# Sort pass of a graph network: steps of 5 tiles instead of 6, code rows without gaps, and two VectorE operands moved to PSUM

## The chip, the cores and the metric

The kernel runs on one core of a Trainium2 chip. The metric is the device time of one execution in microseconds. Engines are called as in the profile: PE (TensorE), PEld (its weight loads), DVE (VectorE), ACT (ScalarE), POOL (GpSimd) and SP (SyncE, which here only issues DMAs). A `q` behind an engine's name means its instruction queue: register, semaphore and DMA-issuing instructions.

## The reference, cut to what matters

Four graph layers run over the same 412,500 edges between 12,500 nodes, each with 16 features. Edges come sorted by their target `dst`. Every layer gathers the features of `src`, forms a message per edge and sums the messages by `dst`.

```
for layer in (gru, edge-network, relational twice, sheaf):
    message[e] = f(x[src[e]], x[dst[e]], type[e], attr[e])
    x = layernorm(x + g(segment_sum(message, dst), x))
```

None of this is touched here. The change is in a pass of the kernel's own ahead of the layers: it sorts the edges by block of 128 target nodes and, within it, by group of 320 source nodes, and writes them as records and as 0/1 selection matrices that the layers then read.

## The kernel before, in words

The edges lie in 3,328 tiles of 128. The 98 blocks of target nodes are taken in 25 quads of Q = 4 blocks; each block's edges lie in 33 to 35 tiles (22 in the last), as the ids of the reference give. A quad is worked in steps, and each step takes C tiles of each of its 4 blocks. With C = 6 that makes 6 steps a quad and 150 in all, rounded up to 152 by steps of padding, because POOL's loop goes by RING = 8.

One step (names as in the code and the profile):

- SP loads the edge attributes into one of the 8 places of `sort_ring` (`load_attrs`, L585), 4 DMAs a step, and waits for them before the next step.
- ACT copies the other fields into the ring (`copy_fields`, L712) and makes the keys of the step AHEAD = 3 later (`make_keys`, L704).
- DVE compares keys pairwise (`sort_same`) and with the numbers 0 to 39 (`sort_hot`, L844). PE counts per key by matmul into `ps_count`. DVE adds the running counts to `sort_cum` and `sort_base`, multiplies `sort_hot` by `sort_cum` into `sort_before` (L866), reduces it to a rank (L872), and turns ranks into row numbers `sort_idx` (L889). `sort_idx` of a step is written while the next step is ranked.
- POOL scatters the step's records with 4 x C indirect DMAs of 128 rows (L688), each with an index column of `sort_idx`. At its first group of four, a step's DMAs count up `scattered`, on which the reuse of the ring's places hangs.

Behind a quad n + 1's ranking, DVE turns the sorted records of quad n into matrices. `read_codes` transposes two code rows per record, SP writes them to DRAM (`keep_codes`, L598) and reads them back broadcast to all partitions (`rows_dst`, L606; `rows_code` in thirds, L613). `build` compares them with constants: L954 for the target side, 9 instructions of L963 for the source side. ACT makes a third matrix from the same codes (`select`, L741 and L755). SP stores the result.

The orders are written by hand. SP: attributes of quad n + 1, then records, codes, rows and stores of quad n. DVE: ranks of n + 1, codes of n, build of its first block, the last `sort_idx` of n + 1, three more builds. ACT: fields and keys of n + 1, then `select` of n. Records of quad n are read only when POOL has begun quad n + 1.

Of the kernel before, what the change touches and what calls it, by code (L numbers as in the profile page):

```python
# [17 lines left out]
F16, F8, I16 = mybir.dt.float16, mybir.dt.float8e4, mybir.dt.int16  # L18
ALU = mybir.AluOpType
# [3 lines left out]
P = 128  # L23
N_NODES = 12500
N_EDGES = 412500
D = 16
# [11 lines left out]
Q = 4  # L38
QUADS = -(-BLOCKS // Q)
C = 6  # L40
RING = 8
AHEAD = 3
HOT_RING = 4
CODE_W = 96
# [30 lines left out]
SIXTH = 1366  # L75
assert all((n >> 1) * SIXTH >> 12 == n // C for n in range(TILES + C))
# [80 lines left out]
def load_and_constants(nc, m, e, a, tables, rec, spills):  # L157

    with ExitStack() as ctx:
# [41 lines left out]
        with nc.Block() as block:  # L201
# [145 lines left out]
            def _(dve):  # L347
# [60 lines left out]
                link(v.tensor_scalar(span_i[:, 2:3], span_i[:, 2:3], 1, None, ALU.arith_shift_right))  # L408
                link(v.tensor_scalar(span_i[:, 2:3], span_i[:, 2:3], SIXTH, None, ALU.mult))
                link(v.tensor_scalar(span_i[:, 2:3], span_i[:, 2:3], 12, None, ALU.arith_shift_right))  # L410
# [64 lines left out]
def sort_pass(nc, m, e, attr, rec, stream, tail, scr):  # L475

    with ExitStack() as ctx:
# [12 lines left out]
        cum = sb("cum", [P, Q, NT])  # L490
# [13 lines left out]
        rows_code = sb("rows_code", [P, NT, PITCH], F16)  # L504
# [8 lines left out]
        ps_total = ps_count[:, :, Q * NT:2 * Q * NT]  # L513
        ps_late_all = pb("ps_late", [P, 512])
# [21 lines left out]
        READY = 6 + C + Q  # L536
# [34 lines left out]
        with nc.Block() as block:  # L571
            @block.sync
            def _(sp):
# [19 lines left out]
                def keep_codes(b, q):  # L593
                    sp.wait_ge(codes_made, b + 1)
                    sp.sem_inc(sp_passed, 1)
                    for k in range(4):
                        at = slice(32 * k, 32 * k + 32)
                        sp.dma_start(scr[q][:, at].rearrange("(k r) s -> r k s", r=32),  # L598
                                     codes_t[at, q, :].rearrange("r (k s) -> r k s", s=32)).then_inc(scr_in[q], 16)

                def spread_dst(n, b, q):
                    sp.wait_ge(scr_in[q], n * 64 + 64)
# [3 lines left out]
                    sp.dma_start(rows_dst[:, :, :], scr[q][0:NT, :].partition_broadcast(P)).then_inc(dst_in, 16)  # L606

                def spread_codes(b, q):
                    for w in range(3):
                        sp.wait_ge(codes_used, b * 3 + w + 1)  # L610
                        sp.sem_inc(sp_passed, 1)
                        js = third(w)
                        sp.dma_start(rows_code[:, js, :], scr[q][NT + js.start:NT + js.stop, :].partition_broadcast(P))\  # L613
                            .then_inc(code_in[w], 16)
# [30 lines left out]
                for q in range(Q):  # L645
                    sp.dma_start(scr[q][:, :], rows_dst[0:CODE_W, 0, :]).then_inc(scr_zeroed, 16)
# [24 lines left out]
            def _(pool):  # L671
                _, end = all_steps(pool)
                with pool.Fori(0, end, RING) as u:
                    for s in range(RING):
# [6 lines left out]
                        for c in range(C):  # L681
                            pool.wait_ge(landed[c & 1], u * (16 * Q * C // 2) + (s * C // 2 + c // 2) * (16 * Q))
                            if c == 1:
                                pool.sem_inc(scattered, 1)
                            else:
                                pool.sem_inc(passed, 1)
                            for q in range(Q):
                                nc.gpsimd.indirect_dma_start(  # L688
                                    out=rec[q], out_offset=bass.IndirectOffsetOnAxis(ap=idx[:, s, q, c:c + 1], axis=0),
                                    in_=ring[:, s, q, c, :], in_offset=None).then_inc(landed[c & 1], 16)  # L690
# [115 lines left out]
            def _(dve):  # L806
# [5 lines left out]
                v.memset(late_base[:, :], float(SLOTS + P * NT)).then_inc(ring_made, 1)  # L812
                v.memset(zero_rec[:, :], 0.0).then_inc(ring_made, 1)
                for c in range(C):
                    v.tensor_scalar(earlier[:, c, :], m.iota[:, 0:C], float(c), None, ALU.is_lt).then_inc(ring_made, 1)
                for k in range(2):
                    v.tensor_scalar(trash.rearrange("p q (c k) -> p k q c", k=2)[:, k, :, :],
                                    m.trash_row[:, :].unsqueeze(2).to_broadcast([P, Q, C // 2]), float(k * P + P * NT), None,
                                    ALU.add).then_inc(ring_made, 1)
# [16 lines left out]
                def find(a):  # L836
# [9 lines left out]
                                    m.iota[:, 0:NT].unsqueeze(1).to_broadcast(shape), ALU.is_equal).then_inc(hot_made, 1)  # L846
# [83 lines left out]
                def read_codes(n, b, q):  # L930
# [4 lines left out]
                    v.tensor_copy(codes[:, q, NT:2 * NT], recb[:, q, :, D + 1:D + 2].squeeze(2)).then_inc(codes_step, 1)  # L935
# [5 lines left out]
                def build(b, q, h):  # L941
# [16 lines left out]
                    for w in range(3):  # L958
# [3 lines left out]
                        for k in range(SPREAD):  # L962
                            last = v.tensor_scalar(hot3[:, js, k, :], rows_code[:, js, 0:P], m.code_of[:, k:k + 1], None, ALU.is_equal,  # L963
                                                   saturate=False)
                        if w == 2:
                            last = v.tensor_scalar(now[:, (HOTS - 1) * P:HOTS * P], rows_code[:, SELF, 0:P], m.code_of[:, 0:1], None,
# [1498 lines left out]
def gnn_kernel(nc, a, out):  # L2465
# [4 lines left out]
    rec = [dram(f"rec{q}", (TRASH + 2 * P, RW)) for q in range(Q)]  # L2470
    scr = [dram(f"scr{q}", (CODE_W, PITCH), F16) for q in range(Q)]
# [3 lines left out]
    with ExitStack() as ctx:  # L2475
        m = memory(nc, ctx)
        with ExitStack() as edges:
# [4 lines left out]
            sort_pass(nc, m, e, a["attr"], rec, stream, tail, scr)  # L2482
# [49 lines left out]
```

## Time and profile before

| | |
|---|---|
| median of 3 runs | 16323.36 us (16316.02 to 16350.39) |
| the profiled execution | 16398.43 us |
| its span | 16396.7 us |
| PE / PEld busy | 59% / 48% |
| DVE busy | 71% |
| ACT busy | 47% |
| POOL busy | 52% |

Shares are means over the whole span. The sort pass is the stretch in which POOL issues L688, and it is read by itself. Busy time of POOL on L688 is that of the instruction alone; the transfer lands later, 7.8 us from issue in the median.

### The profile page before, as it was taken

What the parts mean: (1) busy time and instruction counts of PE and PEld (TensorE: products, weight loads), DVE (VectorE), ACT (ScalarE), POOL (GpSimd) and SP (SyncE); (2) the same over time, 40 slices, a digit from 0 to 9 for tenths busy, and PEclk for the clock granted to TensorE, in tenths of its full rate; (3) what the DMA queues carried; (4) which work ended last, traced back from release to release, by engine and by line L of the source; (5) the groups of instructions that cost most, each with busy time, mean ns of one, the idle gap of its engine ahead of it and who ended that gap; (6) DMA issues with size and microseconds to landing.
All of it is one profiled execution on the core that took longest, in us unless ns stands there. A gap on an engine that the chain in (4) does not pass through costs nothing. (4 is left out here: it accounts for less than half of the span.)

```text
span 16396.7 us, 428525 instructions
## 1 busy us (share of the span) xinstructions
PE 9712.6 (59%) x142367; PEld 7843.8 (48%) x142367; DVE 11642.3 (71%) x22487; ACT 7738.6 (47%) x18097; POOL 8508.9 (52%) x8427
## 2 busy tenths in 40 slices
PE   1000000000000007887999997897996999999998
PEld 0000000000000005666888885665665888888887
DVE  4344454554444457887888887887887999999998
ACT  2233233333332345664666664665663555555554
POOL 1677667766666668991111117998992111111111
PEclk8555555555555559998999998999998999999998
DMA  8243344443343456772222226776773223233222
GB/s 216 78 133 108 108 138 134 142 133 106 110 129 95 125 163 190 219 220 96 104 110 104 109 105 182 225 225 190 225 225 79 84 83 84 83 86 84 84 83 69
DMA packets 1827907, 2159.88 MB, mean 132 GB/s; under 512 B 1047305, under 2 KB 1485147, under 8 KB 1789883
## 3 DMA queue, kind: packets, MB, share of 16 engines
q1 hardware_dynamic: 1704605, 2116.25, 43.1%
q0 software_dynamic: 120960, 41.13, 1.5%
q14 instruction: 242, 1.98, 0.0%
q10 hardware_dynamic: 2078, 0.15, 0.0%
q8 instruction: 22, 0.36, 0.0%
HBM read 1705.51 MB, written 451.28 MB: 132 GB/s over the span
## 5 line engine op out<-in xcount | busy, mean ns | idle before, releaser
L688 POOL DMA_INDIRECT rec<-sort_ring,sort_idx x3648 | 3956.8, 1085 | 2191.7 <-issue 1536.2
L1366 DVE TENSOR_TENSOR e_full<-e_feats,e_masks 128x1280 bf16<-128x1280 bf16 x3537 | 2789.5, 850 | 237.6 <-ACT e_feats L1323 199.7
L741 ACT ACTIVATE sort_apart<-iota,sort_codes 128x128 bf16<-128x128 f32 x3920 | 1198.0, 388 | 2740.6 <-DVE sort_codes_t L939 1395.6
L1266 PE MATMUL e_acc<-e_full,e_sel 128*128 128x384 bf16 (+1 forms) x11760 | 2119.4, 327 | 358.1 <-DVE e_full L1366 358.1
L783 PE MATMUL sort_ps_count<-sort_hot,upper_b 128*128 (+1 forms) x918 | 150.1, 324 | 3609.3 <-DVE sort_hot L844 2757.8
L1518 PE MATMUL e_acc<-e_outer,e_sel 128*128 128x272 f32 x7840 | 1895.8, 397 | 3.9 <-DVE e_outer L1613 3.9
L1321 ACT CAST e_masks<-e_kind 128x1280 bf16<-128x1280 fp8e4 x1179 | 1482.5, 1257 | 775.8 <-DVE e_full L1366 735.4
L783 PEld LDWEIGHTS sort_ps_count<-sort_hot,upper_b 128*128 128x128 bf16 x918 | 95.6, 105 | 3640.9 <-issue 3468.8
L1233 POOL TENSOR_SCALAR e_lo<-iota_b,e_src_lo 128x128 bf16<-128x128 bf16 x1470 | 1702.5, 1158 | 0.0
L1518 PEld LDWEIGHTS e_acc<-e_outer,e_sel 128*128 128x128 f32 x7840 | 1459.1, 190 | 280.3 <-issue 4.1
L1266 PEld LDWEIGHTS e_acc<-e_full,e_sel 128*128 128x128 fp8e4 x11760 | 1060.6, 97 | 1021.2 <-issue 384.3
L1232 POOL TENSOR_SCALAR e_hi<-iota_b,e_src_hi 128x98 bf16<-128x98 bf16 x1470 | 1517.5, 1032 | 59.8 <-POOL e_src_lo L1228 59.8
L2067 POOL TENSOR_TENSOR sheaf_rest<-sheaf_msg 128x256 f32<-128x256 f32 x491 | 345.3, 703 | 1884.4 <-ACT sheaf_msg L2107 1884.4
L1613 DVE TENSOR_TENSOR e_outer<-e_recb,e_feats 128x2720 f32<-128x2720 f32 x393 | 1173.1, 2985 | 0.0
L2088 ACT CAST sheaf_xt<-sheaf_ps_xt 102x512 bf16<-102x512 f32 x981 | 574.1, 585 | 1133.5 <-PE sheaf_ps_xt L2162 1115.7
L790 PE MATMUL sort_ps_late<-sort_late,upper_b 128*128 128x28 bf16 x150 | 30.8, 206 | 1801.6 <-issue 1056.4
L1253 PEld LDWEIGHTS e_got<-own,e_hot 128*128 128x128 fp8e4 x34578 | 1027.6, 96 | 104.4 <-issue 19.9
L1253 PE MATMUL e_got<-own,e_hot 128*128 128x48 bf16 x34578 | 1063.2, 183 | 14.9 <-issue 13.2
L2189 PE MATMUL sheaf_ps_v<-w3v,sheaf_hid 128*128 128x32 f32 x7840 | 1059.1, 280 | 0.0
L1482 POOL CAST e_src_hi<-src_hi 128x18 f32 x98 | 41.7, 425 | 1945.1 <-ACT e_ends L1569 1940.6
L2061 POOL TENSOR_TENSOR sheaf_msg<-sheaf_rest,sheaf_msg 128x256 bf16<-128x256 f32 x492 | 385.7, 784 | 1224.0 <-ACT sheaf_msg L2111 1224.0
L2213 PE MATMUL sheaf_by_src<-sheaf_msg,sheaf_hot_t 128*128 128x16 bf16 x33939 | 1005.8, 169 | 0.0
(456 smaller groups left out, 23978.3 us busy)
## 6 DMA issues: line engine op xcount, KB each, us to landing
e_hot<-stream SPq DMA_DIRECT2D x888, 480.0 KB, 3.7
stream<-sort_made SPq DMA_DIRECT2D x98, 2568.0 KB
e_sel<-stream SPq DMA_DIRECT2D x1176, 160.0 KB, 2.4
e_st<-stream SPq DMA_DIRECT2D x99, 1888.0 KB, 7.3
sheaf_gather<-stream SPq DMA_DIRECT2D x393, 384.0 KB, 3.1
e_hot<-stream SPq DMA_DIRECT2D x294, 448.0 KB, 3.5
sort_rows_dst<-scr SPq DMA_DIRECT2D x98, 1300.0 KB
sort_rows_code<-scr SPq DMA_DIRECT2D x196, 422.5 KB
```

What stands on the lines that cost most here:

```text
L688: nc.gpsimd.indirect_dma_start(out=rec[q], out_offset=bass.IndirectOffsetOnAxis(ap=idx[:, s, q, c:c + 1], axis=0), in_=ring[:, s, q, c, :] ...
L741: last = nc.scalar.activation(apart[:, k & 1, j, :], m.iota[:, :], ACT.Abs, bias=codes[:, q, at:at + 1], scale=-1.0)
L1232: g.tensor_scalar(hi1[h][:, n, :], m.iota_b[:, 0:BLOCKS], src_hi[:, h, n:n + 1], None, ALU.is_equal)
L1233: last = g.tensor_scalar(lo1[h][:, n, :], m.iota_b[:, :], src_lo[:, h, n:n + 1], None, ALU.is_equal)
L1253: last = mm(got[q & 1][:, n * 3 * D:(n + 1) * 3 * D], now[:, at * P:(at + 1) * P], rows, start=k == 0, stop=k == spread - 1)
L1266: last = mm(acc[h][:, 0:cols_all], now[:, n * P:(n + 1) * P], full[q & 1][:, n, :], start=j == 0, stop=j == NT - 1)
L1321: nc.scalar.copy(masks[q & 1][:, :, :, :], kinds.unsqueeze(3).to_broadcast([P, BATCH, TYPES, D]))
L1366: last = v.tensor_tensor(full[q & 1][:, :, 0:cols].rearrange("p j (t k f) -> p j t k f", t=TYPES, k=3)[:, :, :, k, :], feats[q & 1][:, :, ...
L1518: last = mm(acc[h][:, 0:cols], sel[q & 1][:, n, :], outer[q & 1][:, n, :], start=j == 0, stop=j == NT - 1)
L1613: v.tensor_tensor(outer[q & 1][:, :, :].rearrange("p j (w f) -> p j w f", f=D), recb[h][:, js, 0:AW].unsqueeze(3).to_broadcast(shape), fea ...
L2189: last = mm(ps_v[:, at:at + 2 * D], hid[s & 1][:, c * P:(c + 1) * P], m.w3v[:, :], start=False, stop=True, skip_group_check=True)
L2213: last = mm(src_sums((5 * j >> 1) + r), now_t[:, c, r * P:(r + 1) * P], parts[:, p, c, 1, :], start=False, stop=False, skip_group_check=True)
```

## The change

C becomes 5: a step takes 5 tiles of each block, so 7 steps a quad, 175 in all and 176 with padding, and 20 indirect DMAs a step. Tiles that are C wide shrink with it (`sort_hot` from 960 to 800 elements). The numbers 0 to 39 (`iota`) and `sort_cum` now lie in PSUM, where `sort_hot` and `sort_before` read them as one of their two operands. CODE_W becomes 128, and each code row goes to a DRAM tensor of its own, `scr_dst` with rows of 130 and `scr_code` with rows of 128 elements, so that `keep_codes` issues two DMAs where it issued one; `rows_code` in SBUF has no gap between rows. A third spare area of 128 rows takes the records of the odd fifth tile.

```diff
-C = 6
+C = 5
+SPARE = 3
-CODE_W = 96
+CODE_W = P
...
-        cum = sb("cum", [P, Q, NT])
-        rows_code = sb("rows_code", [P, NT, PITCH], F16)
+        rows_code = sb("rows_code", [P, NT, P], F16)
+        cum = pb("cum", [P, 512])[:, 0:Q * NT].rearrange("p (q g) -> p q g", q=Q)
+        iota_all = pb("iota_all", [P, 512])
+        iota = iota_all[:, 0:NT]
...
-                        sp.dma_start(scr[q][:, at].rearrange("(k r) s -> r k s", r=32),
-                                     codes_t[at, q, :].rearrange("r (k s) -> r k s", s=32)).then_inc(scr_in[q], 16)
+                        for n, out in enumerate((scr_dst[q], scr_code[q])):
+                            cols = slice(n * CODE_W // 2, (n + 1) * CODE_W // 2)
+                            sp.dma_start(out[:, at].rearrange("(k r) s -> r k s", r=32),
+                                         codes_t[at, q, cols].rearrange("r (k s) -> r k s", s=32)).then_inc(scr_in[q], 16)
...
                         for c in range(C):
-                            pool.wait_ge(landed[c & 1], u * (16 * Q * C // 2) + (s * C // 2 + c // 2) * (16 * Q))
+                            at = s * C + c
+                            pool.wait_ge(landed[at & 1], u * (16 * Q * C // 2) + (at >> 1) * (16 * Q))
...
-                                    m.iota[:, 0:NT].unsqueeze(1).to_broadcast(shape), ALU.is_equal).then_inc(hot_made, 1)
+                                    iota.unsqueeze(1).to_broadcast(shape), ALU.is_equal).then_inc(hot_made, 1)
...
-                            last = v.tensor_scalar(hot3[:, js, k, :], rows_code[:, js, 0:P], m.code_of[:, k:k + 1], None, ALU.is_equal,
+                            last = v.tensor_scalar(hot3[:, js, k, :], rows_code[:, js, :], m.code_of[:, k:k + 1], None, ALU.is_equal,
```

On DVE, in the loop over a quad's steps, these rows stood in a step before. `REGISTER_ALU` and `ISA` are register instructions of its queue.

```order
L844 REGISTER_ALU
L844 ISA
L844 TENSOR_TENSOR sort_hot<-sort_keys,iota 128x960
L847 REGISTER_ALU
L848 TENSOR_TENSOR sort_same<-sort_same,sort_earlier 128x144
L859 REGISTER_ALU
L860 REGISTER_ALU
L860 ISA
L860 TENSOR_TENSOR sort_cum<-sort_ps_count,sort_base 128x160
```

And these stand there now, in the same place of the step.

```order
L850 REGISTER_ALU
L850 ISA
L850 TENSOR_TENSOR sort_hot<-sort_keys,sort_iota_all 128x800
L853 REGISTER_ALU
L854 TENSOR_TENSOR sort_same<-sort_same,sort_earlier 128x100
L865 REGISTER_ALU
L866 REGISTER_ALU
L866 ISA
L866 TENSOR_TENSOR sort_cum<-sort_ps_count,sort_base 128x160
```

The instructions are the same in number and order; the data ones are narrower, and the loop runs 7 times a quad instead of 6.

On SP, behind the load of a quad's records, the codes were written so (4 blocks, 4 DMAs each).

```order
L589 DMA sort_recb<-rec 128x840 x4
L598 DMA scr<-sort_codes_t 32x3x32 x4
L594 REGISTER_ALU
L598 DMA scr<-sort_codes_t 32x3x32 x4
L594 REGISTER_ALU
L598 DMA scr<-sort_codes_t 32x3x32 x4
L594 REGISTER_ALU
L598 DMA scr<-sort_codes_t 32x3x32 x4
```

Now the first block's part reads so, and the three behind it alike.

```order
L591 DMA sort_recb<-rec 128x840 x4
L602 DMA scr_dst<-sort_codes_t 32x2x32
L602 DMA scr_code<-sort_codes_t 32x2x32
L602 DMA scr_dst<-sort_codes_t 32x2x32
L602 DMA scr_code<-sort_codes_t 32x2x32
L602 DMA scr_dst<-sort_codes_t 32x2x32
L602 DMA scr_code<-sort_codes_t 32x2x32
L602 DMA scr_dst<-sort_codes_t 32x2x32
L602 DMA scr_code<-sort_codes_t 32x2x32
```

SP's queue holds 32 such DMAs a quad instead of 16, all ahead of the first load of rows.

## Rows read from the trace of the kernel before

**Rows 1.** The page's first line.

```profile
span 16396.7 us, 428525 instructions
```

**Rows 2.** Busy time by stretch: sort, rest. Columns: PE, PEld, DVE, ACT, POOL, PEclk, DMA share, GB/s.

```profile
318.00:6152.00 5834.00, 334.99 (x3552) 254.80 (x3552) 2649.24 (x4961) 1972.32 (x5564) 3956.49 (x3648) 0.50 0.39 120
6152.00:16396.70 10244.70, 9342.74 (x138643) 7566.87 (x138643) 8852.11 (x17280) 5689.95 (x12342) 4549.43 (x4760) 0.96 0.46 134
```

**Rows 3.** Groups of instructions, POOL in the sort: busy us, mean ns, idle before.

```profile
L688 POOL DMA_INDIRECT rec<-sort_ring,sort_idx x3648 | 3956.8, 1085 | 2191.7 <-issue 1536.2 <-DVE sort_idx L889 313.8 <-DMA sort_ring<-in_attr 206.3
```

**Rows 4.** Timeline of POOL while DVE ranks: start, duration in us.

```profile
3043.47 1.68 POOL L688 DMA_INDIRECT rec<-sort_ring,sort_idx  x1 [0.30 <-issue]
3045.46 1.68 POOL L688 DMA_INDIRECT rec<-sort_ring,sort_idx  x1 [0.30 <-issue]
3047.44 0.96 POOL L688 DMA_INDIRECT rec<-sort_ring,sort_idx  x1 [0.30 <-issue]
3048.71 0.97 POOL L688 DMA_INDIRECT rec<-sort_ring,sort_idx  x1 [0.30 <-issue]
```

**Rows 5.** Timeline of DVE in the same step.

```profile
3043.16 1.15 DVE L844 TENSOR_TENSOR sort_hot<-sort_keys,iota 128x960 f32 x1
3045.15 1.15 DVE L866 TENSOR_TENSOR sort_before<-sort_hot,sort_cum 128x960 f32<-128x960 f32 x1
3046.33 1.15 DVE L872 TENSOR_REDUCE sort_rank<-sort_before 128x24 f32<-128x960 f32 x1
```

**Rows 6.** Timeline of POOL while DVE builds a block.

```profile
3603.34 0.97 POOL L688 DMA_INDIRECT rec<-sort_ring,sort_idx  x1 [0.30 <-issue]
...
3609.07 1.80 POOL L688 DMA_INDIRECT rec<-sort_ring,sort_idx  x1 [0.30 <-issue]
```

**Rows 7.** Timeline of DVE in the same build.

```profile
3602.11 5.60 DVE L954 TENSOR_SCALAR sort_made<-sort_rows_dst,node 128x4992 fp8e4<-128x4992 f16 x2
3607.63 9.57 DVE L963 TENSOR_SCALAR sort_made<-sort_rows_code,code_of 128x1664 fp8e4<-128x1664 f16 x9
```

**Rows 8.** Timeline of DVE in a slow step and at the next one's start.

```profile
5102.52 0.31 DVE L841 TENSOR_TENSOR sort_same<-sort_keys 128x144 f32 x1 [7.54 <-issue]
5105.33 1.16 DVE L844 TENSOR_TENSOR sort_hot<-sort_keys,iota 128x960 f32 x1 [2.50 <-issue]
...
5157.12 0.31 DVE L841 TENSOR_TENSOR sort_same<-sort_keys 128x144 f32 x1 [8.20 <-issue]
```

**Rows 9.** Busy time by stretch in that slow step, columns as in rows 2.

```profile
5103.00:5157.30 54.30, 2.25 (x24) 1.74 (x24) 7.17 (x21) 1.20 (x4) 40.41 (x42) 0.50 0.12 15
```

**Rows 10.** Instructions of L844: queue's register instruction, ns min/median/max.

```profile
L844 DVEq ALU_OP  x150: 3/40/1395, 304.6 to 5894.9; - x150
```

**Rows 11.** Timeline of SP's queue: attribute loads and code stores of two quads.

```profile
3512.61 27.97 SPq L585 DMA_DIRECT2D sort_ring<-in_attr  x24
3553.91 22.33 SPq L598 DMA_DIRECT2D scr<-sort_codes_t  x16
3663.62 99.94 SPq L585 DMA_DIRECT2D sort_ring<-in_attr  x24
```

**Rows 12.** Busy time by stretch, from one quad's start on DVE to the next, twice.

```profile
3505.00:3654.00 149.00, 13.57 (x144) 10.36 (x144) 106.52 (x202) 79.93 (x229) 101.11 (x85) 0.50 0.58 187
3654.00:3986.00 332.00, 13.57 (x144) 10.35 (x144) 109.12 (x205) 82.44 (x236) 209.09 (x204) 0.50 0.31 92
```

**Rows 13.** Instructions of L914, one at each quad's start on DVE.

```profile
L914 DVE TENSOR_SCALAR sort_trash<-sort_trash x25: 178/179/410, 304.1 to 5856.7; 128x24 f32<-128x24 f32 x25
```

**Rows 14.** Timeline of ACT making matrices: two chunks slow, one fast.

```profile
3569.37 2.44 ACT L741 ACTIVATE sort_apart<-iota,sort_codes 128x128 bf16<-128x128 f32 x8 [5.86 <-remote]
3580.56 2.44 ACT L741 ACTIVATE sort_apart<-iota,sort_codes 128x128 bf16<-128x128 f32 x8 [6.67 <-remote]
...
3604.82 2.44 ACT L741 ACTIVATE sort_apart<-iota,sort_codes 128x128 bf16<-128x128 f32 x8
```

**Rows 15.** Instructions of L954: ns min/median/max.

```profile
L954 DVE TENSOR_SCALAR sort_made<-sort_rows_dst,node x196: 274/2954/5415, 698.4 to 6121.7; 128x4992 fp8e4<-128x4992 f16 x98, 128x128 fp8e4<-128x128 f16 x98
```

More of the change, by code:

```diff
@@ L74 @@
 EVEN = "the count is even, and the loop goes by twos"
-SIXTH = 1366
-assert all((n >> 1) * SIXTH >> 12 == n // C for n in range(TILES + C))
+FIFTH = 3277
+assert all(n * FIFTH >> 14 == n // C for n in range(TILES + C)) and (TILES + C) * FIFTH < 1 << 24
 BOUNDED = "a block's range ends with the last tile, and a step or two of pads follow"
@@ L472, in _, with sort_pass @@
                 v.memset(m.ones_b[:, :], 1.0)
-def sort_pass(nc, m, e, attr, rec, stream, tail, scr):
+def sort_pass(nc, m, e, attr, rec, stream, tail, scr_dst, scr_code):
     with ExitStack() as ctx:
@@ L535, in sort_pass @@
         LAST_BASE = float((QUADS - 1) * P * NT)
-        READY = 6 + C + Q
+        READY = 4 + 2 * C + Q
         SLACK = AHEAD - 1
@@ L612, in spread_codes @@
                         js = third(w)
-                        sp.dma_start(rows_code[:, js, :], scr[q][NT + js.start:NT + js.stop, :].partition_broadcast(P))\
+                        sp.dma_start(rows_code[:, js, :], scr_code[q][js, :].partition_broadcast(P))\
                             .then_inc(code_in[w], 16)
@@ L934, in read_codes @@
                                     None, ALU.add).then_inc(codes_step, 1)
-                    v.tensor_copy(codes[:, q, NT:2 * NT], recb[:, q, :, D + 1:D + 2].squeeze(2)).then_inc(codes_step, 1)
+                    v.tensor_copy(codes[:, q, CODE_W // 2:CODE_W // 2 + NT], recb[:, q, :, D + 1:D + 2].squeeze(2)).then_inc(codes_step, 1)
                     dve.wait_ge(codes_step, b * 3 + 2)
@@ L962, in build @@
                         for k in range(SPREAD):
-                            last = v.tensor_scalar(hot3[:, js, k, :], rows_code[:, js, 0:P], m.code_of[:, k:k + 1], None, ALU.is_equal,
+                            last = v.tensor_scalar(hot3[:, js, k, :], rows_code[:, js, :], m.code_of[:, k:k + 1], None, ALU.is_equal,
                                                    saturate=False)
                         if w == 2:
-                            last = v.tensor_scalar(now[:, (HOTS - 1) * P:HOTS * P], rows_code[:, SELF, 0:P], m.code_of[:, 0:1], None,
+                            last = v.tensor_scalar(now[:, (HOTS - 1) * P:HOTS * P], rows_code[:, SELF, :], m.code_of[:, 0:1], None,
                                                    ALU.is_equal, saturate=False)
@@ L2469, in gnn_kernel @@
     sums = [dram(f"sums{k}", (NODE_PAD + P, D)) for k in range(2)]
-    rec = [dram(f"rec{q}", (TRASH + 2 * P, RW)) for q in range(Q)]
-    scr = [dram(f"scr{q}", (CODE_W, PITCH), F16) for q in range(Q)]
+    rec = [dram(f"rec{q}", (TRASH + SPARE * P, RW)) for q in range(Q)]
+    scr_dst = [dram(f"scr_dst{q}", (CODE_W // 2, PITCH), F16) for q in range(Q)]
+    scr_code = [dram(f"scr_code{q}", (CODE_W // 2, P), F16) for q in range(Q)]
     stream = dram("stream", (BLOCKS, P, ST_CODE // 2), BF16)
@@ L2481, in gnn_kernel @@
             load_and_constants(nc, m, e, a, tables, rec, spills + sums)
-            sort_pass(nc, m, e, a["attr"], rec, stream, tail, scr)
+            sort_pass(nc, m, e, a["attr"], rec, stream, tail, scr_dst, scr_code)
         memory_after_sort(nc, ctx, m)
```

20 lines of the change are left out of this document (10 added, 10 removed).

## The prediction

> **What bounds the kernel now.** I read four views in this order: stretches, groups, timelines of single engines, durations of queue instructions. The sort takes 5834 us of the 16396.7 us span [rows 1, 2]; the 10245 us behind it hold none of the changed code, and the records that they read are the same. So the question is the sort alone. POOL has the most to do there: 3648 indirect DMAs, 3957 us busy, a mean of 1085 ns [rows 3]. Undisturbed, one takes 0.97 us and 0.30 us pass to the next [rows 4], 1.27 us in all, so 4633 us would be POOL's floor. The other 1200 us are two things: DMAs stretched by DVE, 3957 - 3648 x 0.967 = 429 us, and real waits, 5834 - 3957 - 3648 x 0.30 = 783 us, most of them for `sort_idx` and for attributes [rows 3].
>
> The stretching is seen when POOL and DVE are read side by side. Two of the DMAs of a step take 1.68 us instead of 0.97 [rows 4]; they start inside `sort_hot` and `sort_before`, which have two inputs in SBUF. The next one, under the equally long L872 with a single input, takes 0.96 [rows 5]. In a build the DMA under L954 takes 0.97, the one under L963 1.80 [rows 6, 7].
>
> The second finding is what I build on. In some stretches DVE, ACT and SP all become slow while POOL runs at full rate. A rank step, about 7.5 us when fast, takes 54.6 us from L841 to L841 [rows 8]; DVE is busy for 7.2 us of it, POOL issues 42 DMAs, so one per 1.29 us, and the DMA engines are busy for 12% [rows 9]. The time goes between data instructions, "issue" in the view. The queue's register instructions explain it: the same one takes 40 ns in the median and 1395 ns at most [rows 10], and a step has some 35 to 40 of them: 39 x 1.40 = 54.6. SP shows it too: 24 attribute loads take 28 us in one quad and 100 us in the next; 16 code stores take 22 us, 1.40 each [rows 11]. ACT waits 5.9 and 6.7 us between chunks where it otherwise waits for nothing [rows 14].
>
> What turns it on? In the fast steps POOL issues five DMAs per 7.7 us (one per 1.54), since DVE holds two of them up [rows 4]; in the slow ones one per 1.29 [rows 9]. ACT's slow chunks lie where DVE is idle, the fast one follows when L963 stretches POOL's DMAs again [rows 6, 7, 14]. I read this as: POOL at its full rate of 1.27 us for longer than some 10 us starves the three other queues; held to one per 1.5 us or slower it doesn't. Quads alternate: one takes 149 us with POOL held, the next 332 us with 204 DMAs issued [rows 12]; the mean over 24 quads is (5856.7 - 304.1) / 24 = 231 us [rows 13].
>
> **Part by part.** *Five tiles.* 7 x 20 = 140 DMAs a quad instead of 144; with padding 176 x 20 = 3520 instead of 3648: -128 x 1.27 = -163 us on POOL. DVE's step loses 160 columns in each of three instructions (-0.17 us each at 1.15 us for 960) and a little in small ones: 7.0 us when fast, but seven: 49 against 45 us a quad. Slow, a step costs the same 54.6 us, since the register instructions stay; so one more step is one more 54.6. SP has 28 attribute loads a quad for 24, at 1.2 us fast and 4.2 us slow each. On ACT one more pair of copies and keys.
>
> *Operands in PSUM.* `sort_hot` and `sort_before` have one SBUF input left, like L872, so I take the 0.71 us that each costs POOL as gone; bound on the other side: it stays. The instructions themselves: no row has this shape from PSUM; L872's 1.15 for 960 elements is the nearest, zero to 0.1 us more.
>
> The Trainium skill, "SBUF — State Buffer", section "Who interferes with whom", says that a DVE instruction with two SBUF inputs contends with a GpSimd instruction that reads SBUF, and one with at most one, outside the two-port modes, does not. By that rule alone the sum is the first rival's; the same section doubts that tensor_tensor stalls descriptor making at all, and there the trace differs: 1.68 against 0.97 us.
>
> *Code rows without gaps.* The output of L963 keeps its gaps (every third row), its input now has none. L954 is the mirror case, input with gaps and output without, 39 rows; it takes 5415 ns for 4992 columns where 128 take 274 [rows 15], 1.057 ns a column. L963, gaps on both sides, takes 9.57 / 9 = 1.06 us for 1664, half the price [rows 7]. If a mismatch of the two sides is what costs, L963 becomes 0.274 + 1536 x 1.057 ns = 1.90 us, 1.83 from start to start, nine of them 16.4 us: +6.9 us a block, 27.6 us a quad on DVE. Other bound: 9.57 stays. In return POOL is no longer held (0.97 as under L954).
>
> "VectorE: DVE Perf Modes" of the Trainium skill, section "Mode 2×_2P — use both read ports for one tensor", wants the outermost dimensions of source and destination both even, or odd and equal. Here they become 1664 and 13, so by it the fast mode is lost, which speaks against this edit; L954 agrees.
>
> *Code stores.* 16 more DMAs on SP ahead of the first row load: 16 x 0.7 = 11 us when half slow, 22 us when slow [rows 11]. DVE's first build of the quad is queued behind them, and behind that its last `sort_idx`.
>
> **The sum.** POOL's work falls to 140 x 1.27 = 178 us a quad. But all three things that held POOL below its full rate are gone, so whenever POOL has work for over 10 us the queues starve, until it runs dry. I lay out one quad from POOL's start. DVE has two steps ranked ahead; five are left. The first 10 us bring 1.3 steps; then a POOL step of 25.4 us brings 25.4 / 54.6 = 0.47 step, POOL waits some 4 us for an index, and in these DVE, now fast, does the rest: 3.7 x 29.4 = 109 us. Leg A: 119 us. Leg B, records, codes, builds: 7 us for the records, stores 32 x (0.7 to 1.4) = 22 to 45 us, 5 us for the rows, 4 x 23.2 = 93 us of builds: 127 to 150 us; POOL's last two steps run beneath it. Leg C, the next attributes and two ranks on queues that are fast because POOL is dry: 20 us. Together 266 to 289 us. Where the starving is only partial, or builds and ranks overlap better than this chain, it is nearer to 225 (178 of POOL and 47 of waits, as in the mean now). I take 266: 25 x 266 = 6650 against 5834, +816; rounded up for the first and last quads, +850. The profiled execution would be 16398 + 850 = 17248; it lies 75 us above the median of the runs shown, so the forecast for the median is 16323 + 850 = 17173, say 17170.
>
> **The rivals.** *POOL's rate is not the cause of the starving* (something in DVE's or ACT's own waits is, and POOL is fast only because DVE is). For it: both are seen together, and the trace cannot order them in every place. Against: ACT gets fast again in the middle of POOL's work, with L963. Then the gains count: -163 for fewer DMAs, -429 for the stretching, waits kept at 783: 15730. If DVE's and SP's waits shrink with them, as far as 178 us a quad: 25 x 178 = 4450, so -1384 and 14940. Chance 0.38, most of it 15400 to 16100. This one ends on the other side; it decides from where a quad falls below 231 us.
>
> *Only partly starved*: the small two-input instructions and landing waits keep POOL at one DMA per 1.4 us often enough. 225 to 237 us a quad, -150 to +150 us. Chance 0.12, evenly faster, same and slower.
>
> *Code stores and slower builds alone bound it*: POOL's waits stay with DVE, builds cost +27.6 and stores +11 a quad, the fifth tile saves 5: +34 us a quad, +840 us, by another way to my number. It is in the slower case, chance 0.5 together with the forecast.
>
> **Numbers.** Slower case 0.5: 16600 to 17800. A difference under 0.2%, 33 us, is about what a measurement of this kernel can't tell from none. Faster 0.38 + 0.04, same 0.04, slower 0.5 + 0.04. The likeliest case by itself spans 16700 to 17700 (248 to 288 us a quad). For 8 in 10 I leave out the fastest tail below 15500 and the slowest above 17700.
>
> **What would show it.** Right: POOL x3520 with nearly all DMAs at 0.97 us; L963's counterpart at 1.9 us; most rank steps near 50 us while POOL runs; POOL's waits for `sort_idx` and attributes from 783 to above 2000 us; quads no longer alternating, near 266. Wrong: queue instructions near 40 ns while POOL issues one DMA per 1.27 us for tens of us. Then the sort ends near 5200 us or less. If the counterpart of `sort_hot` still stretches DMAs to 1.6 us, PSUM did not do what the second part assumes, and starving stays as it was.

## The result, and the profile after

The changed kernel takes 17901.88 us (median of 8 runs, 17853.79 to 17921.51) against 16309.86 us (median of 8, 16252.39 to 16350.39): a ratio of 1.097, 95% interval 1.095 to 1.099. It is 1592 us slower. The direction was forecast, the size was not: 17170 us, with a range that ended at 17700.

The first line of the page of after, the POOL group of the sort, and the counterpart of the code comparison L963 with what stood in [rows 3, 7]:

```profile
span 17859.8 us, 431702 instructions
L693 POOL DMA_INDIRECT rec<-sort_ring,sort_idx x3520 | 3408.0, 968 | 4165.1 <-issue 2461.2
L969 DVE TENSOR_SCALAR sort_made<-sort_rows_code,code_of 128x1664 fp8e4<-128x1664 f16 x882 | 1643.2, 1938 | 0.0
```

POOL has 128 DMAs fewer and each is shorter (968 ns for 1085), so its busy time falls by 549 us. Its idle time grows from 2191.7 [rows 3] to 4165.1 us, by 1973. Less work on the busiest engine, a longer sort.

Where the time went is seen in the instruction that stands once at each quad's start on DVE (duration ns, first and last start in us), beside [rows 13]:

```profile
L920 DVE TENSOR_SCALAR sort_trash<-sort_trash x25: 176/177/235, 302.6 to 7250.8; 128x20 f32<-128x20 f32 x25
```

The mean quad takes (7250.8 - 302.6) / 24 = 289.5 us, where it took 231.4. That is 24 x 58.1 = 1396 us of the 1463 us between the two profiled spans; the other 67 us lie in the last quad and behind the sort. Over all kernels run here what follows the last quad's start varied from 10528 to 10700 us, so I read nothing into them.

The quads no longer alternate: from the third on they take 289 to 296 us. One of them, by stretch: the whole quad, from POOL's start until the first codes are made, codes and stores, builds. Columns as in [rows 2].

```profile
3434.00:3731.00 297.00, 13.63 (x140) 9.90 (x140) 139.93 (x227) 81.39 (x236) 135.47 (x140) 1.00 0.32 97
3447.00:3600.00 153.00, 9.75 (x100) 7.10 (x100) 31.49 (x105) 0.87 (x4) 109.10 (x113) 1.00 0.15 26
3600.00:3628.00 28.00, 0.00 (x0) 0.00 (x0) 4.22 (x18) 19.63 (x53) 6.99 (x8) 1.00 0.07 8
3628.00:3727.00 99.00, 0.00 (x0) 0.00 (x0) 91.74 (x58) 55.06 (x152) 19.35 (x20) 1.00 0.59 209
```

In the second stretch DVE is busy for 31 us of 153 and the DMA engines for 15%. POOL runs at nearly its full rate there (113 DMAs at 1.27 us are 144 us), and where it stops for long, it is DVE that it waits for. DVE's timeline in it (start, duration, and in brackets the idle time before and what ended it):

```profile
3487.12 0.18 DVE L895 TENSOR_TENSOR sort_idx<-sort_part,sort_over 128x20 f32 x1 [7.52 <-issue]
3491.32 0.18 DVE L903 TENSOR_TENSOR sort_full_rank<-sort_rank,sort_within 128x20 f32<-128x20 f32 x1 [4.02 <-issue]
...
3506.03 0.26 DVE L847 TENSOR_TENSOR sort_same<-sort_keys 128x100 f32 x1 [7.52 <-issue]
3509.52 0.99 DVE L850 TENSOR_TENSOR sort_hot<-sort_keys,sort_iota_all 128x800 f32 x1 [3.23 <-issue]
...
3531.91 0.18 DVE L895 TENSOR_TENSOR sort_idx<-sort_part,sort_over 128x20 f32 x1 [0.48 <-DVE sort_over L891]
3532.22 0.18 DVE L903 TENSOR_TENSOR sort_full_rank<-sort_rank,sort_within 128x20 f32<-128x20 f32 x1
...
3533.82 0.26 DVE L847 TENSOR_TENSOR sort_same<-sort_keys 128x100 f32 x1 [0.49 <-issue]
```

And POOL's:

```profile
3482.61 0.97 POOL L693 DMA_INDIRECT rec<-sort_ring,sort_idx  x1 [0.30 <-issue]
3485.52 0.96 POOL L693 DMA_INDIRECT rec<-sort_ring,sort_idx  x1 [1.94 <-issue]
...
3523.72 0.96 POOL L693 DMA_INDIRECT rec<-sort_ring,sort_idx  x1 [0.30 <-issue]
3533.10 0.96 POOL L693 DMA_INDIRECT rec<-sort_ring,sort_idx  x1 [8.42 <-DVE sort_idx L895]
```

From one `sort_idx` to the next DVE needs 44.8 us. From L903 to the next L847 are 14.7 us at the start of the extract and 1.6 us at its end, with the same instructions; between them POOL stood still for 8.4 us. SP is as slow: its 28 attribute loads of this quad and of the next,

```profile
3441.86 99.76 SPq L587 DMA_DIRECT2D sort_ring<-in_attr  x28
...
3737.64 116.48 SPq L587 DMA_DIRECT2D sort_ring<-in_attr  x28
```

take 3.6 and 4.2 us each. The queue's register instruction ahead of `sort_hot`, as in [rows 10]:

```profile
L850 DVEq ALU_OP  x175: 4/40/1395, 303.1 to 7381.0; - x175
```

### The profile page after: what moved, and what is told of

Read it like the earlier page. It is cut to its first block and busy times, and to the rows that moved or that the text cites. A ratio compares the mean times of both kernels' runs of the same rounds, so it can differ in the third digit from the quotient of the medians.

```text
span 17859.8 us, 431702 instructions
## 1 busy us (share of the span) xinstructions
PE 9685.2 (54%) x142261; PEld 7810.5 (44%) x142261; DVE 12392.2 (69%) x23013; ACT 7761.0 (43%) x18296; POOL 7975.6 (45%) x8299
## 5 line engine op out<-in xcount | busy, mean ns | idle before, releaser
L693 POOL DMA_INDIRECT rec<-sort_ring,sort_idx x3520 | 3408.0, 968 | 4165.1 <-issue 2461.2
L1239 POOL TENSOR_SCALAR e_lo<-iota_b,e_src_lo 128x128 bf16<-128x128 bf16 x1470 | 1788.4, 1217 | 0.0
L969 DVE TENSOR_SCALAR sort_made<-sort_rows_code,code_of 128x1664 fp8e4<-128x1664 f16 x882 | 1643.2, 1938 | 0.0
L1238 POOL TENSOR_SCALAR e_hi<-iota_b,e_src_hi 128x98 bf16<-128x98 bf16 x1470 | 1456.2, 991 | 59.8 <-POOL e_src_lo L1234 59.8
```

The costliest lines, as they stand in the source:

```text
L693: nc.gpsimd.indirect_dma_start(out=rec[q], out_offset=bass.IndirectOffsetOnAxis(ap=idx[:, s, q, c:c + 1], axis=0), in_=ring[:, s, q, c, :] ...
L969: last = v.tensor_scalar(hot3[:, js, k, :], rows_code[:, js, :], m.code_of[:, k:k + 1], None, ALU.is_equal, saturate=False)
L1238: g.tensor_scalar(hi1[h][:, n, :], m.iota_b[:, 0:BLOCKS], src_hi[:, h, n:n + 1], None, ALU.is_equal)
L1239: last = g.tensor_scalar(lo1[h][:, n, :], m.iota_b[:, :], src_lo[:, h, n:n + 1], None, ALU.is_equal)
```

## The experiments

Theory: POOL issuing an indirect DMA every 1.27 us for long slows every register and semaphore instruction of DVE, ACT and SP, and the change took away what had held POOL back. Rivals: these instructions are slow for another reason, and the parts of the change cost what they cost by themselves (a step more, longer builds, more stores).

Two numbers beside the times are counted in the traces. **Slow queue instructions** are DVE's register and semaphore instructions that take over 0.5 us, between the start of the first quad and that of the last (before 1358 of 7141, after 2456 of 8077). The 48 register loads from memory (`TENSOR_LOAD`) are left out, since some 20 of them take over 0.5 us with POOL held or not (23 in the changed kernel, 22 in e5_hold_long). **Slow rank steps** are those of over 20 us from L850's start to L911's end (before 39 of 150, after 69 of 175). The 49 of some expectations goes by a lower limit.

A third view cuts the mean of 21 quads, the third to the 23rd, into stretches, in us. "Ranks" is from the quad's start on DVE to the first code store, "stores" from there to the last one, "rows" from there until DVE begins the builds, "builds" the four builds. What is missing to the quad is the step to the next one, 2 to 3 us.

| kernel | ranks | stores | rows | builds | quad |
|---|---|---|---|---|---|
| before | 124.0 | 22.6 | 8.3 | 69.7 | 227.0 |
| e1_c5 | 145.7 | 17.4 | 8.3 | 68.3 | 242.2 |
| e2_psum | 140.0 | 24.0 | 8.8 | 70.8 | 246.1 |
| e3_code | 84.2 | 43.0 | 9.1 | 105.4 | 243.8 |
| e6_c5_psum | 160.4 | 16.7 | 7.8 | 65.7 | 253.1 |
| after | 159.9 | 30.4 | 6.5 | 93.9 | 293.4 |
| e10_hold_256 | 99.7 | 15.2 | 7.0 | 94.1 | 218.5 |

So of the 66 us that a quad grows by the whole change, 36 lie in the ranks, 8 in the stores and 24 in the builds. The hold of e10_hold_256 takes 60 us off the ranks, 15 off the stores and nothing off the builds.

### Each part alone

**e1_c5**, five tiles a step and what belongs to it:

```diff
-C = 6
+C = 5
+SPARE = 3
-READY = 6 + C + Q
+READY = 4 + 2 * C + Q
-                            pool.wait_ge(landed[c & 1], u * (16 * Q * C // 2) + (s * C // 2 + c // 2) * (16 * Q))
+                            at = s * C + c
+                            pool.wait_ge(landed[at & 1], u * (16 * Q * C // 2) + (at >> 1) * (16 * Q))
```

> The kernel before with five tiles a step alone; operands and code rows as before. Theory (POOL issuing one DMA per 1.27 us for long starves the queues of DVE, ACT and SP): the two-input instructions still hold two of some five DMAs of a fast step, L963 still holds those of the builds, so quads go on alternating. 128 DMAs fewer give up to -163 us; one step more per quad costs 7 us fast and 54.6 us when starved, about one in three is, so 25 x 20 = +500 us at most if slow stretches are bound by DVE's steps, nothing if they are bound by POOL. I expect 16150 to 16500 us. Rival (the step is what costs, with its 35 to 40 register instructions, and the other two parts are innocent): most of the 1592 us shows here, above 17000 us.

Measured: 16694.4 us against 16312.77 (1.024, interval 1.018 to 1.030), +382 us. That lies above my range and below the rival's. 46 of 175 rank steps are slow, 1930 of 8077 queue instructions, and from the third on quads take 219 to 263 us instead of alternating. The mean quad is 241.8 us against 231.4, so the step more costs more than I gave it, and the 128 DMAs fewer don't pay for it. Nor does this part leave the holding of POOL as it was: the two-input instructions are narrower, and the DMAs that start within them take 1.39 and 1.47 us in the median, where they took 1.58 and 1.68. How much of the +382 us is the step and how much is this, no run separates.

**e2_psum**, operands in PSUM:

```diff
-        cum = sb("cum", [P, Q, NT])
+        cum = pb("cum", [P, 512])[:, 0:Q * NT].rearrange("p (q g) -> p q g", q=Q)
+        iota_all = pb("iota_all", [P, 512])
+        iota = iota_all[:, 0:NT]
-                                    m.iota[:, 0:NT].unsqueeze(1).to_broadcast(shape), ALU.is_equal).then_inc(hot_made, 1)
+                                    iota.unsqueeze(1).to_broadcast(shape), ALU.is_equal).then_inc(hot_made, 1)
```

> The kernel before with iota and the running counts in PSUM alone. Theory: in the ranks nothing holds POOL any more, its DMAs there go from 1.68 to 0.97 us, so nearly every rank step is starved (above 40 us), while L963 still holds POOL in the builds. By the legs of the changed kernel's quad (157 us from POOL's start to the code stores, 124 us of stores and builds, 16 us to the next start) with six steps instead of seven, 11 to 20 us less of stores and 27.6 us less of builds: about 250 us a quad against 231, so +475 us, 16500 to 17100 us. Rival (less contention is less time, starving has another cause): -429 us of stretch go, 15800 to 16000 us.

Measured: 16782.13 us (1.0285, 1.0228 to 1.0342), +469 us. Its groups of POOL and of one of the two instructions that were changed:

```profile
L690 POOL DMA_INDIRECT rec<-sort_ring,sort_idx x3648 | 3795.3, 1040 | 2685.7 <-issue 1551.9 <-DMA sort_ring<-in_attr 516.0 <-DVE sort_idx L892 330.7
L847 DVE TENSOR_TENSOR sort_hot<-sort_keys,sort_iota_all 128x960 f32 (+1 forms) x151 | 173.6, 1150 | 137.7 <-issue 137.7
```

The instructions last as long as before (1150 ns), the DMAs that start within them take 0.97 us, POOL's DMAs are 45 ns shorter in the mean, and POOL idles 494 us more. An edit whose only effect on POOL's and DVE's own instructions is less contention makes the kernel 2.9% slower; the rival's sign is wrong. The time lies in my range, but the picture behind it was too strong: I wanted nearly every rank step slow, and 54 of 150 are (39 before), with 2064 of 7141 slow queue instructions.

**e3_code**, code rows without gaps:

```diff
-CODE_W = 96
+CODE_W = P
-        rows_code = sb("rows_code", [P, NT, PITCH], F16)
+        rows_code = sb("rows_code", [P, NT, P], F16)
-                        sp.dma_start(scr[q][:, at].rearrange("(k r) s -> r k s", r=32),
-                                     codes_t[at, q, :].rearrange("r (k s) -> r k s", s=32)).then_inc(scr_in[q], 16)
+                        for n, out in enumerate((scr_dst[q], scr_code[q])):
+                            cols = slice(n * CODE_W // 2, (n + 1) * CODE_W // 2)
+                            sp.dma_start(out[:, at].rearrange("(k r) s -> r k s", r=32),
+                                         codes_t[at, q, cols].rearrange("r (k s) -> r k s", s=32)).then_inc(scr_in[q], 16)
```

> The kernel before with ungapped code rows alone, with the 16 additional code stores a quad. Theory: the counterpart of L963 takes 1.94 us instead of 1.06 and no longer holds POOL: +7.9 us a block, 27 to 31 us a quad, +11 to +20 us for stores, and POOL is at full rate through the builds, so ranks that run beneath or after them are starved: quads of 260 to 290 us, +700 to +1400 us, 17000 to 17700 us. Rival (only the longer builds count, where DVE is bound): half of the quads, those of 149 us, lengthen by 47 us, +590 us at most, 16500 to 16900 us, and the number of starved rank steps stays near 49.

Measured: 16709.03 us (1.0239, 1.0182 to 1.0296), +396 us: my number was missed, the rival's met, though it wanted 49 slow rank steps and there are 3. DVE's groups of the row comparison and of `sort_hot`:

```profile
L956 DVE TENSOR_SCALAR sort_made<-sort_rows_dst,node 128x4992 fp8e4<-128x4992 f16 x196 | 551.2, 2854 | 1354.4 <-DMA sort_rows_dst<-scr_dst 742.0 <-issue 612.3
...
L846 DVE TENSOR_TENSOR sort_hot<-sort_keys,iota 128x960 f32 (+1 forms) x152 | 175.1, 1152 | 7.6 <-issue 7.6
```

The ranks, where two-input instructions still hold POOL, are fast (7.6 us of issue in all), and take 84 us a quad for 124; only 245 of DVE's 7141 queue instructions are slow. POOL now issues its DMAs at 0.97 us each under the builds, and SP is slow beside it: a store takes 43.0 / 32 = 1.3 us. But the 16 stores of the kernel before took 22.6 / 16 = 1.4 us each, so what is new is their number, +20 us a quad. The builds take 36 us more, of which 36 x 0.80 = 29 us are the longer code comparisons alone. DVE idles 1354 us ahead of the row comparison (before 580), 742 of them put down to the rows' DMA. I had expected ranks and builds both to be starved. This part thus costs mainly what it costs by itself, stores at the starved price and longer builds, and saves in the ranks most of what it costs there.

**e6_c5_psum**, the changed kernel without the code part (the code and store lines of e3_code taken back):

> The changed kernel without the code part: five tiles and operands in PSUM, code rows with gaps, one scratch tensor, 16 stores. Alone the two gave +382 and +469 us, the code part +396 us, in sum 1247 of the 1592 us. Theory: with the ranks free of holds in both, the code part here costs what DVE's builds and SP's stores lengthen (27.6 + 7 to 20 us of a quad of 289.5 us), since DVE is on the path all through the quad: 242 to 255 us a quad, 16650 to 17050 us. Rival (the parts simply add up): 16313 + 382 + 469 = 17160 us.

Measured: 16858.26 us (1.0374, 1.0325 to 1.0423), some 300 us below the sum of the two parts (16310 + 382 + 469); 59 slow rank steps. That is inside my range. So the code part adds 17902 - 16858 = 1044 us on top of the other two and 396 alone. The stretches show where: between this kernel and the changed one the ranks don't grow (160.4 and 159.9 us), the stores grow by 14 us and the builds by 28. It is the code part's own lengthening, paid in full because DVE is on the path all through the quad; alone it was partly paid back by faster ranks. More starving is not what the last part adds, except in SP's stores, 0.95 us each against 0.48 in e10_hold_256.

### Holding POOL

**e4_hold** is the changed kernel, and POOL does more in it:

```diff
+        idle = sb("idle", [P, Q * C, 64], BF16)
+        idled = sem("idled")
+                pool.sem_inc(idled, Q * C)
+                        pool.wait_ge(idled, u * (Q * C) + (s + 1) * (Q * C))
                                 nc.gpsimd.indirect_dma_start(
                                     out=rec[q], out_offset=bass.IndirectOffsetOnAxis(ap=idx[:, s, q, c:c + 1], axis=0),
                                     in_=ring[:, s, q, c, :], in_offset=None).then_inc(landed[at & 1], 16)
+                                nc.gpsimd.memset(idle[:, c * Q + q, :], 0.0).then_inc(idled, 1)
```

> The changed kernel with one addition that does no useful work: after each indirect DMA POOL zeroes a small tile of 64 columns, and waits once per step for those of the step before. POOL thus does strictly more, and issues one DMA per 1.5 us or slower. Theory: the starving ends, rank steps take 7 to 10 us, quads fall from 289 us to about POOL's own time, 140 x (1.5 to 1.7) = 210 to 240 us plus some waiting: 16000 to 17200 us, faster than the changed kernel. Rival (POOL's rate is not the cause): POOL's 3520 x 0.3 = 1056 us come on top or are hidden in its waits: 17900 to 18950 us, and rank steps stay near 50 us.

Measured: 16919.69 us (1.0368 of before, 1.0306 to 1.043), 982 us less than the changed kernel, by adding 3520 useless instructions. POOL's two groups:

```profile
L697 POOL DMA_INDIRECT rec<-sort_ring,sort_idx x3520 | 3443.9, 978 | 2546.7 <-issue 1986.4 <-DMA sort_ring<-in_attr 313.0 <-remote 123.0
L700 POOL MEMSET sort_idle<- 128x64 bf16 x3520 | 588.0, 167 | 29.0 <-issue 22.9
```

The sign and the time are the theory's, but the starving did not end: 48 rank steps are slow. The memset lies mostly in the gap between two DMAs; they come every 1.302 us (median) instead of 1.273. **e5_hold_long**, **e10_hold_256** and **e9_hold_160** differ from e4_hold in the tile's columns alone (`64` becomes `384`, `256`, `160`).

> The changed kernel with the longer hold: the zeroed tile has 384 columns instead of 64. With 64 the memset took 167 ns, lay for the most part in the 0.30 us between two DMAs, and the DMAs came every 1.30 us; I estimate 0.4 us for 384 columns and one DMA per 1.45 to 1.55 us. Theory (the rate is what starves, gradually): at about 6.5 DMAs per 10 us some 20% of the queue instructions are slow (with the short hold 17% at six, 47% at seven), fewer than 20 rank steps above 20 us, quads of 213 us of POOL and 20 to 40 us of waits: 16500 to 16900 us, no slower than the short hold's 16920 us though POOL does 700 us more. Rival (it was having something between the DMAs, not their rate): starved steps stay at 48 and the 0.2 us more per DMA come on top, 17400 to 17700 us.

> The changed kernel with a hold of 160 columns. From the two measured (64: 167 ns, 384: 435 ns) I estimate a memset of 0.25 us and one DMA per 1.38 us; without waits a quad would be 140 x 1.38 = 193 us. With one per 1.30 us a third or more of the queue instructions were slow, with one per 1.57 none. Theory (gradual): still partly starved, some 10% slow, quads of 205 to 225 us: 15850 to 16400 us. Rival (a sharp edge near 1.3 us): nothing is slow and a quad is 197 us, 15650 us. Other rival (the edge lies near 1.5 us): as with the short hold plus the longer memsets, 16900 us or more.

> The changed kernel with a hold of 256 columns: memset 0.33 us, one DMA per 1.46 us by estimate, 140 x 1.46 = 204 us a quad and about 5 us of waits as with the long hold. Theory: almost nothing is starved, POOL's rate alone bounds the sort: 24 x (224.8 - 209) = 380 us less than the long hold's 16358, so 15950 to 16050 us. Rival (DVE's and SP's own path of a quad bounds before POOL does): 16200 us or more.

| kernel | median from one DMA to the next, us | DVE's slow queue instructions, of 8077 | mean quad, us | 140 DMAs at that rate, us | time, us |
|---|---|---|---|---|---|
| after, no hold | 1.273 | 2456 | 289.5 | 178 | 17902 |
| e4_hold, 64 | 1.302 | 1753 | 250.8 | 182 | 16920 |
| e9_hold_160 | 1.388 | 1380 | 218.3 | 194 | 16200 |
| e10_hold_256 | 1.468 | 427 | 214.9 | 206 | 16098 |
| e5_hold_long, 384 | 1.571 | 0 | 224.8 | 220 | 16358 |

The queue's register instruction of `sort_hot` (L855 here) and the quad marker in e5_hold_long, then the marker in e10_hold_256:

```profile
L855 DVEq ALU_OP  x175: 40/40/40, 303.3 to 5772.1; - x175
L925 DVE TENSOR_SCALAR sort_trash<-sort_trash x25: 175/437/511, 302.8 to 5697.1; 128x20 f32<-128x20 f32 x25
```

```profile
L925 DVE TENSOR_SCALAR sort_trash<-sort_trash x25: 175/237/444, 302.3 to 5460.7; 128x20 f32<-128x20 f32 x25
```

40 ns at the least, the median and the most, where the changed kernel had up to 1395. Nothing was changed but what POOL does between its DMAs, and counted alike, DVE's and ACT's queues have no slow instruction left, and SP's 19 of 5423, at most 0.72 us (1575 in the changed kernel, up to 1.41). The memset itself as the cause is excluded by the series: all four have it, and slow instructions fall from 1753 to 0 with its length alone. POOL's timeline in e5_hold_long shows the pattern:

```profile
3400.58 0.97 POOL L697 DMA_INDIRECT rec<-sort_ring,sort_idx  x1 [0.17 <-issue]
3401.55 0.43 POOL L700 MEMSET sort_idle<- 128x384 bf16 x1
3402.15 0.97 POOL L697 DMA_INDIRECT rec<-sort_ring,sort_idx  x1 [0.17 <-issue]
```

Now POOL is the bound: 224.8 us a quad against 220 of its own. Between 1.27 and 1.57 two costs cross, and of the four lengths 256 columns is best: 16097.68 us, 0.9841 of before (0.978 to 0.9903; 4 runs). This kernel beats both, the one before by 1.6%. My ranges were a little off: e5_hold_long came out 142 us below its range (I had expected some starving left), e10_hold_256 48 us above (5% of the instructions were still slow); e9_hold_160 is inside with more slow instructions (17%) than the 10% given. No sharp edge shows.

### The same hold in the other kernels

**e7_before_hold** is the kernel before with the short hold, **e8_c5_psum_hold** is e6_c5_psum with it.

> The kernel before with the short hold alone (64 columns after each indirect DMA). Theory: starving is there too, so the hold shortens its long quads; 49 starved rank steps become fewer, POOL pays 0.03 us for each DMA that is not held anyway, about 100 us: 15900 to 16300 us, the mean quad 215 to 231 us. Rival (before, POOL's own work bounds the sort and nothing is to be had): +50 to +150 us, 16360 to 16470 us.

> Five tiles and operands in PSUM with the short hold, code rows with gaps. By theory the hold takes from e6 what it took from the changed kernel in proportion to the starved time: 982 us there with 69 slow rank steps, so 300 to 700 us here, to 16100 to 16600 us. Rival: the hold helped the changed kernel only by what its long builds left over, less than 150 us here.

Measured: 16234.29 us for e7_before_hold (0.998, 0.9958 to 1.0002), which is inside the expected range but can't be told from no change; the quads stop alternating (mean 219.4 us), and slow rank steps fall from 39 to 18. 16161.5 us for e8_c5_psum_hold (0.9926, 0.9894 to 0.9957): -697 us against e6_c5_psum, the top of what I had expected.

**e11_c5_psum_256** and **e12_before_256** have the 256 columns.

> Five tiles and operands in PSUM without the code part, hold of 256 columns. With nothing starved POOL bounds: 140 DMAs at 1.46 us, and those under L963 stretched by up to 0.8 us each, some 25 to 30 of them a quad, of which the memset takes part: quads of 209 to 230 us, 15950 to 16500 us. Theory says that the code part, which cost +1043 us on top of the other two (17902 against 16858), costs nothing or gains once the rate is held: at or above the same kernel with ungapped rows. Rival (its longer builds and 16 more stores cost by themselves): this kernel is over 300 us below that one.

> The kernel before with a hold of 256 columns. POOL: 144 DMAs at 1.46 us are 210 us, and the stretched ones (two of five in a rank step, 20 to 30 of a quad's builds) add up to 0.7 us each: 230 to 245 us a quad against 231 without a hold, so 16250 to 16700 us. Theory: with the rate held in both, the change as a whole gains: the changed kernel with this hold is 300 to 600 us below this one, the opposite sign of the plain comparison. Rival: the change loses with a held rate too.

Measured: 16395.93 us (1.0043, 1.0016 to 1.0071) and 16587.74 us (1.015, 1.0089 to 1.0211), both inside their ranges. POOL's groups in e12_before_256 (the stretch from 300 to 6200 us):

```profile
L692 POOL DMA_INDIRECT rec<-sort_ring,sort_idx x3549 | 3970.5, 1119 | 1061.9 <-issue 924.0 <-POOL sort_idle L695 132.2 <-DMA rec<-sort_ring,sort_idx 5.8
L695 POOL MEMSET sort_idle<- 128x256 bf16 x3548 | 1169.6, 330 | 2.5
```

At this hold nearly nothing is starved in any of the three (35 slow queue instructions of 7141, 362 and 427 of 8077), and the parts show what they are worth without starving: five tiles and PSUM operands -192 us (16588 to 16396), the code part -298 us (to 16098), together -490 us. Their plain effect was +1592 us. The code part's longer builds and 16 more stores, +1044 us on top of the others without a hold, cost nothing once POOL is the bound, and POOL's DMAs under the builds are no longer stretched. Holding is no gain by itself: the kernel before loses 1.5% by this hold, since its two-input instructions and builds stretch POOL's DMAs besides (1119 ns in the mean).

## Why the prediction was right in its mechanism and wrong in its size

**POOL and the holds: right.** 968 ns for every DMA (0.97 forecast), stretching gone; the 0.71 us that each two-input instruction cost POOL went with the second SBUF operand. By "SBUF — State Buffer" of the Trainium skill, section "Who interferes with whom", an instruction with at most one SBUF input, outside the two-port modes, does not contend with GpSimd; the trace agrees: the 104 DMAs that start within the new `sort_hot` take 0.968 us in the median. For L872, the prediction's example, the DMA shown begins only as the instruction ends (3047.44 against 3047.48 us). The reading holds all the same: 39 DMAs start well inside L872, and their mean is 0.966 us.

**L963's counterpart: right.** 1.94 us against 1.90 forecast; the median of L963 in the trace of before is 1.14. By "VectorE: DVE Perf Modes" of the Trainium skill, section "Mode 2×_2P — use both read ports for one tensor", the fast mode is lost here; the trace agrees.

**Starving by POOL's rate: right, and now shown, for DVE and SP.** Holding POOL takes it away, in the changed kernel (2456 slow instructions to 0), in e6_c5_psum (2242 to 362 in e11_c5_psum_256) and in the kernel before (1358 to 35 in e12_before_256). ACT is another matter: of its queue instructions 504 of 6116 were slow before, and only 79 of 6857 in the changed kernel, since it waits for the codes while POOL runs. The prediction's reading that ACT gets fast with L963 [rows 14] is loose: the chunk at 3604.82 begins 2.8 us before that block's L963; POOL had been held until 3600.4 by the L963 of the block ahead. The first rival (POOL's rate is not the cause, chance 0.38) falls with e2_psum, e4_hold and e5_hold_long; no kernel run here comes near its 15730 us. The third rival (stores and builds alone, +840) fails as the whole cause: 36 of the 66 us that a quad grew are in the ranks, and e10_hold_256 has the same builds and is faster than before. But its two terms are real where DVE is on the path, +32 us a quad together. The second (partly starved) is what e4_hold and e9_hold_160 look like, not the changed kernel.

**Signs in the profile.** Waits above 2000 us: right (4165 - 3520 x 0.30 = 3109). Quads no longer alternating: right. Most rank steps near 50 us: too much; 69 of 175 exceed 20 us, and in the quad shown the indices come 7, 35, 45, 7 and 43 us apart.

**The sum: leg A was mis-sized.** In the quad shown above leg A lasts from POOL's start at 3447.0 to the first codes at 3600.6: 154 us for 119. Leg B, codes, stores and builds, lasts to 3727: 126 us, where 127 to 150 was forecast and 127 taken, 7 of them for the records, which lie in leg A as measured. Leg C lasts until POOL's next start at 3742.9: 16 us for 20. 296 us in all for 266. The step that failed is "in these DVE, now fast, does the rest: 3.7 x 29.4 = 109 us". Two things were off. POOL's pauses are too short or too rare: one of 1.9 us left DVE slow, with 14.7 us from L903 to the next L847; only that of 8.4 us let it through a step at full speed. Four steps took 34.6 + 44.8 + 7.1 + 43.4 = 130 us, 32.5 each and not 29.4. And the sum went straight from the last index to the code stores, while DVE has the rest of that step to do, which no row of mine priced: from the index at 3582.4 to the first codes are another 18 us, with POOL at full rate on the indices just made. Over 21 quads the legs are 144.0, 134.1 and 15.3 us, 293.4 in all: leg A is too short by 25 us, leg B by 7, leg C too long by 5.

The miss of 17902 - 17170 = 732 us is made of more than this. The mean quad of all is 289.5 us, 23.5 over 266, which is 24 x 23.5 = 564 us of the 614 between the profiled execution (17861.62 us) and the 17248 forecast for it; the rest is rounding, the last quad and what follows it. Another 78 us I had taken off, because the profiled execution of before lay above the median, and that of after lies 40 us below its own: this part of the miss is chance. The same working gave "266 to 289" for a quad, and 289 is what came; I took the low end, and a range that ended at 288.

**Not foreseen: the interaction.** Apart the parts cost +382, +469 and +396 us, 1247 in sum; together 1592. Five tiles and PSUM operands together cost some 300 us less than their sum, and the code part costs 648 us more on top of them than alone. Alone, it makes the ranks 40 us a quad shorter; on top of the others the ranks stay as slow as they were, and its 42 us of builds and stores are paid in full. Why the ranks get faster only in the first case is argued, not shown: there the two-input instructions still hold POOL. The prediction had all this only as a whole, and by parts it underrated the fifth tile.

**Open.** What POOL's DMA does that the other queues' register instructions must wait for, no trace here shows, nor why PE's queue is spared (of its 2248 queue instructions in the changed kernel's sort one, a `DRAIN`, takes over 0.5 us). The hold was only tried with a memset, so that it is the rate, and not some other effect of an instruction between two DMAs, rests on the four lengths.

## What to carry to other kernels

When an engine's instructions are short and its idle time is "issue", read its queue's register instructions. Here a median of 40 ns beside a maximum of 1395 ns meant a queue that something slowed, and the cause lay in what another engine issued just then. Contention that stretches a producer may be the throttle that keeps its consumers alive; before removing it, ask at what rate the producer then runs and who can't stand that rate, and try the same change with the rate held on purpose. And before you call a cost an interaction, cut the quad into stretches: here two thirds of the last part's cost was plain build time that nothing hid any more. Here a held rate turned +1592 us into -234 us.

## What the runs showed that was not expected

- The starving is gradual in POOL's rate and steep: from one indirect DMA per 1.273 us to one per 1.302, a step of 2%, it lost 29% of DVE's slow queue instructions and 982 us; at one per 1.571 us none of 8077 was left.
- A slow queue instruction mostly takes 0.70 us, some 1.40, and in slow stretches they come 1.40 us apart; lengths between are rare.
- A memset of POOL costs 167, 249, 329 and 435 ns for 64, 160, 256 and 384 bf16 columns, about 0.84 ns a column. Behind an indirect DMA of 0.97 us the shortest hides almost wholly in the 0.30 us gap.
- The granted TensorE clock in the sort is 0.50 in the profile of before and 1.00 in that of after, though PE does much the same there (335 and 337 us busy). Of the changed kernel's runs some list a mean clock of 0.98 and some 0.77, with times of 17818 to 17922 us all the same; PE is busy for 5% of the sort, and no difference by the clock shows in these times.
